# The opening of an eight-sequence Hyena and feed-forward kernel: sequence 1 in split form, another order of the fill work, and first loads from two queues

## The diff under test

The first loads come from two queues: the two halves of sequence 0 and later loads from the sync engine's, and the two halves of the k weights, the v weights and the filter from ScalarE's. `project32_k` takes the k projection of sequence 0 by halves as they land, and there are six warm-up products rather than eight. Sequence 1 is projected by `project`, the split form, and the first half of its q projection stands ahead of `inverse(0)` on TensorE. VectorE does `residual1(0)` ahead of `shifted(1, 1)`, and `split_x1T(0)` between the two filter products of sequence 1. ScalarE and GpSimd get another order: GpSimd splits sequence 1, computes `deviation(0, 0)` ahead of the last part of w1, and has three parts of w2, then wo and the tables behind `add_products(1, ...)`. TensorE waits for w2 part by part in the first `ffn_down_hi` rather than for all of it.

```diff
--- before.py
+++ after.py
         ld_tab, ld_cols, ld_b2, ld_rw = sem("ld_tab"), sem("ld_cols"), sem("ld_b2"), sem("ld_rw")
-        ld_wqkv = [sem(f"ld_wqkv{n}") for n in range(3)]
+        ld_wqkv = [None] + [sem(f"ld_wqkv{n}") for n in (1, 2)]
         ld_bo, ld_wo, ld_w1, ld_w2, ld_ssm = sem("ld_bo"), sem("ld_wo"), sem("ld_w1"), sem("ld_w2"), sem("ld_ssm")
...
         ld_u1 = sem("ld_u1")
+        ld_u0 = [sem(f"ld_u0_{n}") for n in range(KD)]
+        ld_wk = [sem(f"ld_wk{n}") for n in range(KD)]
         edge_step, edges_set = sem("edge_step"), sem("edges_set")
...
-        started = [(u_hi_done, FILL), (u_lo_done, FILL), (kvT_lo_done, FILL),
+        started = [(u_hi_done, 1), (u_lo_done, 1), (kvT_lo_done, FILL),
                    (y2_hi_done, 1), (y2_lo_done, 1), (r2_ready, 2), (score_ready, 2), (h_lo_done, NG), (ffn_ready, 2), (gate_ready, 1), (tanh_done, 1),
...
         def _(sp):
-            sp.dma_start(u_f[:, :, :], uT[0]).then_inc(ld_u, 16)
-            sp.dma_start(wqkv_f[:, 0, :], wqkvT[:, 0, :]).then_inc(ld_wqkv[0], 16)
+            for k in range(KD):
+                sp.dma_start(u_f[:, k, :], uT[0][:, k, :]).then_inc(ld_u0[k], 16)
             sp.dma_start(cols[:, :], cols_in).then_inc(ld_cols, 16)
-            sp.dma_start(wqkv_f[:, 1, :], wqkvT[:, 1, :]).then_inc(ld_wqkv[1], 16)
+            sp.dma_start(skip[:, :], drow).then_inc(ld_ssm, 16)
             sp.dma_start(tables[:, :], tables_in).then_inc(ld_tab, 16)
-            sp.dma_start(skip[:, :], drow).then_inc(ld_ssm, 16)
-            sp.dma_start(ssm[:, :, :], ssmT).then_inc(ld_ssm, 16)
+            sp.dma_start(u1_f, uT[1]).then_inc(ld_u1, 16)
             sp.dma_start(wqkv_f[:, 2, :], wqkvT[:, 2, :]).then_inc(ld_wqkv[2], 16)
-            sp.dma_start(u1_f, uT[1]).then_inc(ld_u1, 16)
             for done, one in started:
...
             def load_u(s):
-                sp.wait_ge(u_hi_done, s)
-                sp.wait_ge(u_lo_done, s)
-                if s == FILL:
+                if s == 2:
                     sp.wait_ge(qkv_ready, 3)
+                else:
+                    sp.wait_ge(u_hi_done, s)
+                    sp.wait_ge(u_lo_done, s)
                 sp.dma_start(u_f[:, :, :], uT[s]).then_inc(ld_u, 16)
...
-            def project32(s, m, e):
-
-                src = (u_f[:, :, :], u1_f)[s]
-                if e == 0:
-                    pe.wait_ge((ld_u, ld_u1)[s], 16)
-                    pe.wait_ge(ld_wqkv[m], 16)
-                    if m == 1:
-                        after(pe, kvT_hi_done, s)
-                    else:
-                        after(pe, conv_step[m // 2], 4 * s)
+            def project32_k():
+
                 for k in range(KD):
-                    last = pe.matmul(projected(s, m, e), wqkv_f[:, m, k * D + e * P:k * D + (e + 1) * P],
-                                     src[:, k, :], start=k == 0, stop=k == KD - 1)
-                if e == 1:
-                    last.then_inc(qkv_ready, 1)
-                elif s == 0 and m < 2:
-                    last.then_inc(half_ready, 1)
-
-            def project(s, which=range(3)):
+                    pe.wait_ge(ld_u0[k], 16)
+                    pe.wait_ge(ld_wk[k], 16)
+                    for e in range(KD):
+                        last = pe.matmul(projected(0, 0, e), wqkv_f[:, 0, k * D + e * P:k * D + (e + 1) * P],
+                                         u_f[:, k, :], start=k == 0, stop=k == KD - 1)
+                        if k == KD - 1:
+                            last.then_inc((half_ready, qkv_ready)[e], 1)
+
+            def project32(m):
+
+                pe.wait_ge(ld_wqkv[m], 16)
+                for e in range(KD):
+                    for k in range(KD):
+                        last = pe.matmul(projected(0, m, e), wqkv_f[:, m, k * D + e * P:k * D + (e + 1) * P],
+                                         u_f[:, k, :], start=k == 0, stop=k == KD - 1)
+                    if e == 0 and m < 2:
+                        last.then_inc(half_ready, 1)
+                last.then_inc(qkv_ready, 1)
+
+            def project(s, which=range(3), parts=range(KD)):
...
                     pe.wait_ge(u_hi_done, s + 1)
-                    if s == FILL:
+                    if s == 1:
                         pe.wait_ge(wqkv_hi_done, m + 1)
...
                             pe.wait_ge(gelu_done, NG * (s - FILL))
-                    for e in range(KD):
+                    for e in parts:
                         es = [slice(k * D + e * P, k * D + (e + 1) * P) for k in range(KD)]
...
                                         for k in range(KD)], late=(u_lo_done, s + 1) if e == 0 else None)
-                    last.then_inc(qkv_ready, 1)
+                    if e == KD - 1:
+                        last.then_inc(qkv_ready, 1)
...
-                pe.wait_ge(w2_hi_done, NG)
-                pe.wait_ge(w2_lo_done, NG)
-                pe.wait_ge(b2_set, 1)
-                pe.wait_ge(sel_set, 1)
                 pe.wait_ge(r2_ready, 2 * s + t + 1)
...
                         pe.wait_ge(gelu_done, NG * s + f // 2 + 1)
+                        if s == t == 0:
+                            pe.wait_ge(w2_hi_done, f // 2 + 1)
+                            pe.wait_ge(w2_lo_done, f // 2 + 1)
                     fs = slice(f * D, (f + 1) * D)
...
+                if s == t == 0:
+                    pe.wait_ge(b2_set, 1)
+                    pe.wait_ge(sel_set, 1)
                 pe.matmul(FFN[t][:, 0, :], sel[:, :], b2_hi[:, :], start=False, stop=True).then_inc(ffn_ready, 1)
...
             pe.wait_ge(warm_set, 1)
-            keep_warm(bank[2], 8)
-            for e in range(KD):
-                project32(0, 0, e)
-            for e in range(KD):
-                project32(0, 1, e)
+            keep_warm(bank[2], 6)
+            project32_k()
+            project32(1)
             filters(0)
...
             forward32(0)
-            for e in range(KD):
-                project32(0, 2, e)
-            for m in range(2):
-                for e in range(KD):
-                    project32(1, m, e)
+            project32(2)
+            project(1, which=(0, 1))
+            project(1, which=(2,), parts=(0,))
             inverse(0)
-            project32(1, 2, 0)
-            project32(1, 2, 1)
+            project(1, which=(2,), parts=(1,))
             attention_out32(0)
...
             def split_u(s):
-                act.wait_ge(ld_u, 16 * s)
-                if s > FILL:
+                if s == 1:
+                    act.wait_ge(ld_u1, 16)
+                else:
+                    act.wait_ge(ld_u, 16 * (s - 1))
                     act.wait_ge(qkv_ready, 3 * s)
-                act.activation(u_hi[:, :, :], u_f[:, :, :], ACT.Copy).then_inc(u_hi_done, 1)
+                act.activation(u_hi[:, :, :], u1_f if s == 1 else u_f[:, :, :], ACT.Copy).then_inc(u_hi_done, 1)
...
+            for k in range(KD):
+                act.dma_start(wqkv_f[:, 0, k * D:(k + 1) * D], wqkvT[:, 0, k * D:(k + 1) * D]).then_inc(ld_wk[k], 16)
+            act.dma_start(wqkv_f[:, 1, :], wqkvT[:, 1, :]).then_inc(ld_wqkv[1], 16)
+            act.dma_start(ssm[:, :, :], ssmT).then_inc(ld_ssm, 16)
             act.wait_ge(zeroed, 3)
...
             first_tap(0, 0)
-            split_wqkv(0)
+            act.wait_ge(ld_wk[0], 16)
+            split_weight(ld_wk[1], wqkv_hi[:, 0, :], wqkv_f[:, 0, :], wqkv_hi_done)
+            split_u(1)
             split_wqkv(1)
-            split_wqkv(2)
-            split_weight(ld_tab, tab_hi[:, :], tables[:, 0:2 * P], tab_hi_done)
             act.wait_ge(filt_ready, 1)
...
             keep_kvT(0)
+            split_wqkv(2)
             for n in range(2):
...
                 act.activation(H[:, 1, 1, n, :], H[:, 1, 0, 1 - n, :], ACT.Copy).then_inc(filt_set, 1)
+            first_tap(0, 1)
             split_w1(0)
-            first_tap(0, 1)
+            first_tap(1, 0)
             split_w1(1)
-            first_tap(1, 0)
-            split_u(2)
             split_w1(2)
...
             split_weight(ld_wo, wo_hi[:, :], wo_f[:, :], wo_hi_done)
-            split_w2(0)
-            split_w2(1)
-            split_w2(2)
+            split_weight(ld_tab, tab_hi[:, :], tables[:, 0:2 * P], tab_hi_done)
+            split_u(2)
             first_tap(1, 1)
...
             act.activation(sel[:, :], sel_f[:, :], ACT.Copy).then_inc(sel_set, 1)
+            split_w2(0)
+            keep_kvT(1)
+            split_w2(1)
+            split_w2(2)
             split_w2(3)
-            keep_kvT(1)
             norm1(0)
...
             make_kv(1)
+            residual1(0)
             shifted(1, 1)
-            residual1(0)
+            filter_products(1, 0)
+            split_x1T(0)
+            filter_products(1, 1)
             set_b2()
-            filter_products(1, 0)
-            filter_products(1, 1)
-            split_x1T(0)
             schedule(dve, body, start=1)
...
                 pool.wait_ge(u_hi_done, s + 1)
-                if s > FILL:
```

(18 more changed lines are left out.)

## The computation

```python
def hyena(u):                      # S = 8 sequences of L = 256 rows, D = 256
    q, k, v = u @ Wq.T + bq, u @ Wk.T + bk, u @ Wv.T + bv
    q, k = dwconv3(q, convq_w, convq_b), dwconv3(k, convk_w, convk_b)   # causal, 3 taps
    kv = k * v
    y = irfft(rfft(kv, 2 * L) * rfft(ssm_kernel, 2 * L))[..., :L]       # long convolution
    return ((y + kv * D_skip) * q) @ Wo.T + bo

def ffn(x):                        # top-k takes 256 of 256 rows, so all of them
    weight = sigmoid(x @ router_weight + router_bias)
    return x + weight[..., None] * (gelu(x @ w1 + b1) @ w2 + b2)

x = layernorm(u + hyena(u))
out = layernorm(ffn(x))
```

## Where the time went without the edit

| | |
|---|---|
| time, median of 3 runs | 197.07 us (196.98 to 198.67) |
| the profiled execution, its time | 196.69 us |
| the profiled execution, its span | 194.7 us |
| granted TensorE clock, mean share of full speed | 0.997 |
| TensorE busy | 184.9 us, 95% of the span |
| VectorE busy | 156.7 us, 80% |
| GpSimd busy | 109.2 us, 56% |
| ScalarE busy | 102.8 us, 53% |
| the chain that ended last, share by engine | TensorE 79%, VectorE 9%, issue 5%, ScalarE 3%, GpSimd 2% |

### Its profile

One profiled execution on the slowest core, in us unless ns is written; L12 is line 12 of the kernel. 1 busy time (PEld: TensorE's weight loads), 2 busy tenths in 40 slices (PEclk: granted clock), 3 DMA queues, 4 the chain that ended last, 5 costly groups with the idle time before them and its releaser, 6 DMA issues.

```text
span 194.7 us, 4149 instructions
## 1 busy us (share of the span) xinstructions
PE 184.9 (95%) x1452; PEld 179.5 (92%) x1452; DVE 156.7 (80%) x392; ACT 102.8 (53%) x239; POOL 109.2 (56%) x119
## 2 busy tenths in 40 slices
PE   7999995999999999999999999999999989999990
PEld 7787995999999999999999999999999989998990
DVE  2669799949998689959997799959996899547853
ACT  3668725682527913694537823693547725741800
POOL 1495999793746736663836645663836345941111
PEclk9999999999999999999999999999999999999998
DMA  6993020000300050000500050000200030010101
GB/s 183 349 408 101 3 108 2 3 2 3 108 0 0 2 151 16 3 0 6 156 3 0 7 161 0 0 3 10 97 3 2 3 108 0 0 57 2 54 3 54
DMA packets 7130, 10.57 MB, mean 54 GB/s; under 512 B 707, under 2 KB 5062, under 8 KB 6854
## 3 DMA queue, kind: packets, MB, share of 16 engines
q1 hardware_dynamic: 7110, 10.31, 16.1%
HBM read 8.21 MB, written 2.10 MB: 53 GB/s over the span
## 4 chain that ended last, share of the span: by engine, by line
PE 79%; DVE 9%; issue 5%; ACT 3%; POOL 2%; POOLq 0%; DVEq 0%; ACTq 0%
PE bank L300 13%; PE bank L439 8%; PE bank L443 8%; PE bank L440 8%; PE bank L380 7%; PE bank L304 7%; PE bank L488 6%; PE bank L489 6%; PE bank L497 6%; PE bank L326 3%; PE bank L431 2%; PE bank L310 2%; DVE acc L749 2%; PE bank L398 1%; POOL rstd L1022 1%
## 5 line engine op out<-in xcount | busy, mean ns | idle before, releaser
L632 ACT ACTIVATE h_f<-bank,cols 128x256 f32<-128x256 f32 x64 | 30.8, 487 | 33.5 <-PE bank L443 33.4
L1015 POOL TENSOR_TENSOR h_lo<-h_f,h_hi 128x512 fp32r<-128x512 f32 x28 | 37.0, 1328 | 11.3 <-ACT h_hi L634 10.5
L1022 POOL TENSOR_TENSOR rstd<-var_eps,mhalf 128x2 f32<-128x2 f32 x15 | 11.0, 734 | 44.4 <-DVE var_eps L831 44.4
L439 PE MATMUL bank<-x1T_hi,w_hi 128*128 128x256 f32 x128 | 33.5, 287 | 0.5 <-ACT x1T_hi L622 0.5
L440 PE MATMUL bank<-x1T_hi,w_lo 128*128 128x256 f32 x128 | 32.8, 281 | 0.0
L488 PE MATMUL bank<-w_hi,h_hi 128*128 128x256 f32 x128 | 32.6, 292 | 0.0
L489 PE MATMUL bank<-w_lo,h_hi 128*128 128x256 f32 x128 | 31.6, 282 | 0.0
L634 ACT ACTIVATE h_hi<-bank,cols 128x256 fp32r<-128x256 f32 x56 | 27.6, 493 | 0.0
L749 DVE SCALAR_TENSOR_TENSOR acc<-bank,cols,acc 128x255 f32<-128x255 f32 (+1 forms) x64 | 26.5, 472 | 0.1
L439 PEld LDWEIGHTS bank<-x1T_hi,w_hi 128*128 128x128 f32 x128 | 24.1, 188 | 0.9 <-ACT x1T_hi L622 0.9
L488 PEld LDWEIGHTS bank<-w_hi,h_hi 128*128 128x128 f32 x128 | 24.1, 188 | 0.4 <-DVE h_hi L898 0.2
(11 more groups left out here) (113 smaller groups left out, 460.8 us busy)
## 6 DMA issues: line engine op xcount, KB each, us to landing
x_f<-u_in SPq DMA_DIRECT2D x8, 256.0 KB, 2.9
w_f<-w_in SPq DMA_DIRECT2D x2, 1024.0 KB, 7.2
u_f<-uT_in SPq DMA_DIRECT2D x7, 256.0 KB, 3.0
out<-r SPq DMA_DIRECT2D x7, 256.0 KB, 3.2
wqkv_f<-wqkvT_in SPq DMA_DIRECT2D x3, 256.0 KB, 2.9
tables<-tables_in SPq DMA_DIRECT2D x1, 320.0 KB, 4.3
ssm<-ssmT_in SPq DMA_DIRECT2D x1, 256.0 KB
h_f<-uT_in SPq DMA_DIRECT2D x1, 256.0 KB, 4.6
```

The source lines that it names most:

```text
L439: pe.matmul(hid(s, g)[:, j, :], w1_hi[:, fs[k]], x1T_hi[:, k, :], start=k == 0, stop=False)
L632: last = act.activation(h_f[:, g, j, :], hid(s, g)[:, j, :], ACT.Gelu_apprx_tanh, bias=bias)
L1015: pool.tensor_tensor(h_lo[:, 2 * g:2 * g + 2, :], h_f[:, g, :, :], h_hi[:, 2 * g:2 * g + 2, :], ALU.subtract).then_inc(h_lo_done, 1)
```

## A guess before measuring

The prediction took TensorE, busy 95% of the span, as the bound; the opening's gain of about 2.0 us is swallowed by the late h_lo on GpSimd, so 197.07 + 3.0 = 200.1 us, range 197.8 to 201.6.

## Measured

Run time went up by 3.7%.

The change makes the kernel slower: 204.99 us (204.04 to 205.52, five runs) against 197.07 us, a ratio of 1.037 (95% interval 1.032 to 1.042). The profiled execution has a span of 202.5 us, 7.8 us more than before. The page of the changed kernel shows a gap on TensorE that was not there before in the ninth and tenth of its 40 slices, a lower granted clock in the tenth and eleventh, and smaller gaps in the fourth and seventh.

What follows compares the result with a forecast made beforehand.

Steps and rivals of the forecast that it cites:

- a queue on GpSimd: GpSimd, between z of sequence 1 and add_bo: five rests instead of one, 5.8 us, so the first h_lo starts at 42.2 us.
- TensorE would wait about 4 us for it: TensorE reaches the products that read h_lo near 42.4 us, waits about 4 us and ends them at about 47.5 us.
- z of sequence 1: Filter sum of sequence 1: expected at about 35.0 us, hardly earlier than the 35.24 us before.
- The head start of 0.9 us: Opening: two warm-up products fewer and the halved loads start the work about 0.9 us earlier.
- Taking the residual chain first: Opening: putting the residual chain first was to add to the 0.9 us earlier start; no size of its own given.
- The sizes of the queue: GpSimd: five rests of together 5.8 us, add_bo 1.4 us, four h_lo at 1.29 us each, ending at 47.4 us.
- the gain of 2.0 us: Opening on TensorE: sequence 0's transposes start near 29.3 us instead of 31.32, a gain of about 2.0 us.
- The products behind the last h_lo: TensorE: the products that read h_lo end at about 47.5 us, with the last h_lo ending at 47.4 us.
- The transposes of sequence 0: TensorE, opening: they should start near 29.3 us instead of 31.32, a gain of about 2.0 us.
- this wait: TensorE, opening: inverse(0) now stands behind a projection that must wait for VectorE; no size given.
- The way to the other side: GpSimd never idles after z of sequence 0, h_lo starts near 38 us, no wait forms: 195.1 us; faster by over 1% 0.12.

## Looking back

### Why the prediction was wrong in size and right in direction

The main cause of the slowdown is a queue on GpSimd: five subtractions that make low halves of weights (three parts of w2, wo, the tables) now stand behind the wait for z, the filter sum of sequence 1, where one stood before, and so ahead of h_lo, the low halves of h of sequence 0, which TensorE needs. With the four that had been moved put back ahead of z, with ScalarE's copies that feed them, and everything else as in the changed kernel, the kernel took 198.75 us instead of 204.99; with nothing but the deferral in the old kernel it took 201.79 us instead of 197.31. The prediction named this queue, and that TensorE would wait about 4 us for it; it waited 3.4. It forecast 200.1 us in a range to 201.6, and the kernel took 204.99: 3.0 us were forecast, 7.9 came. So the mechanism was right, and terms of the sum were too small or missing. By milestones of the two traces the missing 4.8 us of the span lie in the first three of these steps.

- **z of sequence 1, which starts the queue, was to end at about 35.0 us.** It ended at 37.22, 2.2 us later. The head start of 0.9 us came to nothing: the k projection of sequence 0 did start 0.86 us earlier (3.77 against 4.63 us), but the v projection, whose weights landed 5.1 us after their issue at 1.65 us, ended at 8.81 us, against 8.78 before. The constants that the taps need (cols) landed 1.8 us later, and the filter sums of sequence 0 ended at 19.34 us, against 18.72. Taking the residual chain first moved 1.9 us of taps (28.34 to 30.23 us) behind it on VectorE, and x1T_lo, 0.7 us (32.06 to 32.75), now stood between the filter products of sequence 1, so the last of these ended at 34.54 us, against 33.32 before. And z ended 2.68 us behind that product, against 1.92 before, although x1T_lo no longer lay between: b_lo and b_hi (1.00 and 0.28 us) stood there now, while GpSimd was at its add. The last filter product in the kernel before:

```profile
32.64 0.68 DVE L793 TENSOR_TENSOR MB<-bank,H 128x512 f32<-128x512 f32 x1
```

- **The sizes of the queue.** The five subtractions were to take 5.8 us and took 6.1; the four h_lo were to take 5.2 and took 5.40. With z this puts the end of the last one at 50.18 us, where 47.4 was forecast. TensorE was to reach the products that read h_lo near 42.4 us (43.17 before; with the gain of 2.0 us that the prediction counted on it would have been 41.2) and reached them at 44.63, so its wait was shorter than forecast although it ended later.
- **TensorE's clock had no term.** During the two products behind a wait of 1.91 us the granted clock fell to 0.50 of full speed, that is 1.2 of 2.4 GHz, and it stayed there through three more waits of 0.4 to 0.6 us with two products between each. The products behind the last h_lo then ended 0.85 us after it, where 0.1 was forecast, and the stretch up to the next such set took 6.10 us instead of 4.87. With warm-up products put into those waits, and GpSimd's queue as it was, the clock stayed at 1.00, these two took 0.57 and 4.87 us, and the time was 202.60 us: 2.4 us less, of which the rows show 1.5 as clock. The Trainium skill, in "TensorE: Matmul & The Clock Gate", section "What's actually happening", says that the clock has these two levels and that recent activity releases it; the trace agrees, with 0.50 from 48 to 52 us and 1.00 with the waits filled.
- **The transposes of sequence 0 were to come near 29.3 us, a gain of about 2.0 us.** They came at 30.68 us, a gain of 0.64. The product back to time of sequence 0 (`inverse(0)`) started at 21.04 us, 2.16 us later than before: besides the late filter sums, TensorE had waited 1.70 us for VectorE's taps in the half of the q projection of sequence 1 that now stands ahead of it. The prediction named this wait and gave it no price. The gain that was left is gone again by 34.69 us, where TensorE waits 1.43 us for the filter products that had been pushed back, a wait that the kernel before does not have. The prediction expected the gain to be swallowed later, by the queue; it was gone before that.
- **The way to the other side, at 195.1 us, was that GpSimd never idles after z of sequence 0.** It did idle, 1.48 us ahead of the reciprocal deviation and 2.00 us ahead of z of sequence 1. Even with the four subtractions put back the kernel stayed 1.4 us slower than before (198.75 against 197.31 us), so the opening by itself does not win the 2.0 us that this case had counted on.

The sum closes: 3.0 forecast, 2.2 for z, 0.5 for the sizes, 0.75 for the products behind the last h_lo and 1.2 for the clock up to the next set make 7.7, and the span grew by 7.8 us. By itself the deferral costs 4.5 us, and the changed kernel with the four subtractions put back 1.4; the other 2.0 us came only with both. That fits z, which ended 2.8 us later in the changed kernel than with the deferral alone (37.22 against 34.40 us) and started the same queue: in the five kernels with this queue the fourth h_lo ended 12.95 to 13.16 us behind z. What of the 1.4 us belongs to which part of the opening was not separated: with the first loads alone put back as before, the kernel took 204.34 us, which the runs cannot tell from 204.99.

### What to carry to other kernels

Moving work "to where there is room" on an engine that is 55% busy is safe only if the room is not in front of something that the bounding engine needs: add up the engine's list from the event that starts it to that point, and compare the sum with the moment at which the consumer arrives. A semaphore wait that precedes a run of work in an in-order list (here z, ahead of the subtractions) holds back all of it, also the part that has nothing to do with the event, and hands on every delay of that event.

When the end of a gap on TensorE is forecast, the products behind it should be counted at the lower clock as a possible case. In all four kernels here in which TensorE waited for the four h_lo with only two products between the waits, the clock fell to 0.50; in the kernel before, one wait of 1.96 us with unbroken work behind it left the clock at 1.00. These are few cases, and no rule.

### What the runs showed of the hardware that was not expected

Some VectorE operations on data in SBUF end only after GpSimd's operation beside them. In the changed kernel b_lo, 256 elements on one partition, took 1.00 us and ended 0.27 us after GpSimd's add (34.02 to 35.30 us); in the kernel before, where GpSimd was idle when it started, it took 0.41, and GpSimd's reciprocal deviation, which started 0.05 us after it, took 0.95 us instead of 0.72. With set_b2 (b_lo and b_hi) moved away, the filter sum that came first took 1.38 us instead of 0.69. Other operations are not held: the filter products, which read PSUM, took 0.68 us with or without GpSimd beside them, and the two batch-norm statistics, which read one operand in SBUF, took 0.75 us in the kernel before with GpSimd at work beside them (at 26.32 us) and with GpSimd idle (at 47.55 us). The Trainium skill, in "SBUF — State Buffer", section "SBUF: two separate sides", says that a VectorE operation with two inputs in SBUF and a GpSimd operation that reads SBUF take turns on one shared pair of ports, and that the one that starts first holds it for its whole instruction; these rows agree. So here moving the operation that paid only handed the wait to the next one.

With loads issued from two queues, a small third one landed later: cols, 16 KB, issued at 1.65 us on the sync engine's queue in both kernels, landed 4.4 us after its issue in the changed kernel and 2.6 us in the kernel before. In the traces of the other kernels it took 4.0 to 5.2 us with two queues and 2.7 and 2.9 us with one. The Trainium skill, in "DMA: Bandwidth & Descriptors", section "Issuing engines are not separate DMA queues", says that transfers from all issuing engines interleave on the same 16 DMA engines; these traces agree.
